# Key-sum row carried by transfers, plain first q,k products, and a listed order of front, scores, outputs and updates

**Profile.** How to read it: one execution, slowest core, us unless ns; L and a number is a source line. 1 busy time by engine, 2 the same in 40 slices (tenths; PEclk the granted TensorE clock), 3 DMA queues, 4 the chain that set the end, 5 groups by cost and what they waited for, 6 DMA issues and landing times.

```text
span 181.5 us, 4825 instructions
## 1 busy us (share of the span) xinstructions
PE 166.9 (92%) x1952; PEld 138.3 (76%) x1952; DVE 119.4 (66%) x319; ACT 71.4 (39%) x147; POOL 75.9 (42%) x88
## 2 busy tenths in 40 slices
PE   0288799999997999999999999999999999999993
PEld 0176698888875878698888988888787788889892
DVE  1799869999999989899796886311808236212210
ACT  2427998715976932601710371025160240000000
POOL 6024730199239417439977852891180200000000
PEclk9999999999999999999999999999999999999999
DMA  5999700000002020020020100010000000000001
GB/s 199 272 415 418 289 4 2 0 2 0 0 4 60 4 60 1 4 60 4 0 61 4 58 5 0 4 58 0 4 4 0 4 0 4 4 0 0 36 22 58
DMA packets 3764, 9.61 MB, mean 53 GB/s; under 512 B 448, under 2 KB 848, under 8 KB 3616
## 3 DMA queue, kind: packets, MB, share of 16 engines
q1 hardware_dynamic: 3456, 8.93, 13.1%
q0 software_dynamic: 144, 0.33, 1.2%
q10 hardware_dynamic: 144, 0.07, 0.2%
HBM read 8.27 MB, written 1.05 MB: 51 GB/s over the span
## 4 chain that ended last, share of the span: by engine, by line
PE 85%; DVE 8%; DMA 3%; ACT 1%; issue 1%; SPq 0%; ACTq 0%
PE bank L651 38%; PE bank L824 15%; PE bank L838 8%; PE bank L835 4%; PE bank L806 3%; DMA work<-x 3%; PE bank L798 2%; PE bank L767 2%; PE bank L815 2%; PE bank L747 2%; PE bank L734 2%; PE bank L736 2%; PE bank L781 1%; DVE xnT L910 1%; DVE stats L890 1%; PE bank L675 1%
## 5 line engine op out<-in xcount | busy, mean ns | idle before, releaser
L824 PE MATMUL bank<-down,mid 128*128 128x256 f32 x128 | 28.9, 380 | 0.0
L824 PEld LDWEIGHTS bank<-down,mid 128*128 128x128 f32 x128 | 24.7, 196 | 2.3
L651 PE MATMUL bank<-xnT,up_p 128*128 128x512 f32 x96 | 25.3, 402 | 0.0
L651 PE MATMUL bank<-xnT,gate_p 128*128 128x512 f32 x96 | 25.1, 400 | 0.0
L651 PE MATMUL bank<-early_p,xnT 128*128 128x512 f32 (+1 forms) x96 | 21.3, 372 | 4.0 <-DVE early_p L959 2.7
L1053 DVE TENSOR_TENSOR mid<-sil,bank 128x512 f32<-128x512 f32 x16 | 10.8, 683 | 18.5 <-PE bank L651 18.1
L651 PEld LDWEIGHTS bank<-early_p,xnT 128*128 128x128 f32 x96 | 16.2, 203 | 6.7 <-DVE early_p L959 3.1
L547 ACT ACTIVATE sil<-bank 128x512 f32<-128x512 f32 x16 | 9.6, 598 | 28.0 <-PE bank L651 22.0
L651 PEld LDWEIGHTS bank<-xnT,gate_p 128*128 128x128 f32 x96 | 17.6, 188 | 3.7
L651 PEld LDWEIGHTS bank<-xnT,up_p 128*128 128x128 f32 x96 | 17.5, 188 | 3.7
L386 POOL TENSOR_TENSOR qz<-phi,zt 128x256 f32<-128x256 f32 x8 | 7.5, 940 | 22.5 <-DVE zt L1061 22.5
(11 more groups left out here) (139 smaller groups left out, 305.0 us busy)
## 6 DMA issues: line engine op xcount, KB each, us to landing
work<-x SPq DMA_DIRECT2D x4, 256.0 KB, 5.9
prob<-w_gu SPq DMA_DIRECT2D x2, 512.0 KB, 9.9
mid<-w_gu SPq DMA_DIRECT2D x2, 512.0 KB, 10.9
down<-w_down SPq DMA_DIRECT2D x1, 1024.0 KB, 13.3
phi<-x SPq DMA_DIRECT2D x4, 256.0 KB, 2.6
out<-phi SPq DMA_DIRECT2D x4, 256.0 KB, 2.0
early<-w_vr SPq DMA_DIRECT2D x1, 528.0 KB, 7.9
early<-w_qk SPq DMA_DIRECT2D x1, 512.0 KB, 3.9
```

Of the source, the lines that this page charges most:

```text
L651: mm = t_.matmul(out_, lhs(a), rhs(b), start=i == 0, stop=i == n - 1)
L824: mm = t_.matmul(place("down", g)[:, 0:HID], mid[:, m, group_cols(g, HT)], down[:, m, :], start=m == 0, stop=m == MC - 1)
```

**Timings so far.**

| what | value |
|---|---|
| median of 3 runs (lowest to highest) | 184.01 us (183.61 to 184.81) |
| profiled execution: time, span | 183.69 us, 181.5 us |
| TensorE matmul busy | 166.9 us (92%) |
| VectorE busy | 119.4 us (66%) |
| ScalarE busy | 71.4 us (39%) |
| GpSimd busy | 75.9 us (42%) |
| chain that ended last, by engine | PE 85%, DVE 8%, DMA 3%, ACT 1% |
| VectorE: a mask of the scores, 128x256 (L1082), x32 | 414 ns each |
| load of x again / store of out, 256 KB, issue to landing | 2.6 us / 2.0 us |

**Task.**

```python
xn = layernorm(x)                          # eps 1e-5
# branch 1: linear attention with decay, 16 heads of 16
q, k, v = xn @ Wq, xn @ Wk, xn @ Wv        # q, k rotated (rope), then phi = elu + 1
beta = clip(sigmoid(xn @ Wg + bg), 0.8, 0.9995)
for t in tokens:                           # per head
    S = S * beta[t] + outer(phi_k[t], v[t])
    z = z * beta[t] + phi_k[t]
    y[t] = (phi_q[t] @ S) / (sum(phi_q[t] * z) + 1e-6)
attn = y @ Wo + bo
# branch 2: top-8 experts of 512 by two key halves, and a gated MLP of 1024
scores, indices = top-8 of the pair sums of two top-8 lists of (xn @ W_q) @ keys
ew = silu(xn . down_embed[indices]) * softmax(scores)
experts = sum_k ew[k] * up_embed[indices[k]]
mlp = (silu(xn @ gate_w) * (xn @ up_w)) @ down_w
out = x + attn + mlp + experts
```

**Change tried.**

- The last row of the key sums, decayed, goes to a tensor in HBM and comes back broadcast to all partitions by two transfers; VectorE adds it. The product with the identity column goes. The key sums are kept undecayed, and the denominator's formula follows.
- The q,k products of chunks 0 and 1 are plain float32 products on a plain copy of x transposed; the later ones stay split.
- The front is a list of its own, with its banks listed. Square roots come in blocks of tiles (0, 1, 2 and 3 together), with epsilon as the bias.
- Scores, masks, outputs, updates, state steps, dot products and weights of a chunk each have their own list of places. From some chunks on, the scores of chunk c+1 stand in the slot of the outputs of chunk c, and updates stand behind outputs. The order of the large products is another too.

```diff
-FRONT = 3
-ORDER_TEXT = """r0 k3 t0 g0 r1 h0 t1 u0 g1 u1 g2 h1 g3 u2 h2 g4 k4 u3 u4 g5 u5 h3 g6 g7 k5 u6 u7 k6 d0 d1 d2 p0 g8 o0 p1 k7 o1
-p2 d3 p3 o2 g9 o3 u8 h4 g10 g11 u9 h5 u10 h6 h7 g12 u11 u12 g13 g14 g15 u13 u14 u15 p4 d4 p5 d5 o4 p6 d6 p7 o5 o6 d7 o7"""
+FRONT_TEXT = "x0 x1 k0 k1 x2 x3 v0 v1 x4 x5 x6 k2 x7 v2 v3 v4 v5 v6 v7"
+FRONT_BANKS = "0 1 2 3 4 5 6 7 0 1 2 3 4 5 6 7 0 1 2"
+ORDER_TEXT = """r0 r1 t0 g0 t1 k3 u0 g1 u1 h0 h1 g2 u2 u3 g3 u4 g4 g5 h2 g6 k4 k5 h3 u5 u6 g7 u7 k6 d0 d1 d2 g8 d3 u8 g9 g10 p0
+u9 u10 p1 g11 o0 g12 k7 u11 p2 u12 p3 o1 g13 h4 h5 g14 u13 g15 u14 o2 u15 h6 h7 o3 p4 d4 d5 p5 o4 d6 p6 o5 p7 d7 o6 o7"""
-Z_AT = (10, 12, 22, 26, 33, 40, 49, 55)
-T_AT = (16, 20, 25, 29, 37, 47, 51, 58)
-MANY_BANKS = 15
+BLOCKS = ((0,), (1,), (2, 3))
+Z_AT = (8, 14, 21, 25, 30, 45, 50, 59)
+T_AT = (16, 19, 25, 30, 37, 49, 56, 64)
+S_AT = (17, 22, 27, 32, 38, 52, 60, 65)
+M_AT = (18, 23, 28, 33, 38, 53, 60, 66)
+Y_AT = (22, 27, 32, 38, 52, 60, 65, 68)
+U_AT = (17, 22, 27, 32, 38, 52, 60, 65)
+V_AT = (17, 22, 27, 32, 38, 52, 60, 65)
+D_AT = (6, 12, 21, 27, 33, 40, 51, 59)
+W_AT = (12, 18, 23, 28, 34, 46, 53, 61)
+MANY_BANKS = 2
...
+def ahead(c):
+    return c >= 1 and S_AT[c] <= Y_AT[c - 1]
...
+            for n in range(len(ORDER)):
+                for T in chunks(S_AT, n):
+                    if T < NG // 2:
+                        sp.wait_ge(S["u_done"], T + 1)
+                        sp.wait_ge(S["tr_done"], T + 1)
+                        sp.dma_start(phi[:, T, :], x[T]).then_inc(S[f"x_again{T}"], 16)
+                for c in chunks(Z_AT, n):
+                    if c < NT - 1:
+                        sp.wait_ge(S["carry_row"], c + 1)
+                        sp.dma_start(carried[c:c + 1, :], carry[P - 1:P, :]).then_inc(S["carry_out"], 16)
+                        sp.wait_ge(S["carry_out"], 16 * (c + 1))
+                        sp.dma_start(carry[:, :], carried[c:c + 1, :].broadcast_to([P, HID])).then_inc(S["carry_ready"], 16)
...
             def queries_keys(t):
-                if t == 0:
+                wait_place_free(pe, "qk", t)
+                if t < 2:
+                    pe.wait_ge(S["qk_in"], 16)
+                    for g in range(2):
+                        pe.wait_ge(S[f"x_plain{g}"], 1)
+                    for k in range(KC):
+                        mm = t_.matmul(place("qk", t)[:], x_plain[:, k, t * P:(t + 1) * P], early_w(WQK)[:, k, :], start=k == 0, stop=k == KC - 1)
+                    mm.then_inc(S["qk_done"], 1)
+                    return
+                if t == 2:
                     pe.wait_ge(S["qk_w_lo"], 1)
...
-                zb = bank[7][:, HID:2 * HID]
-                mm = t_.matmul(zb, con("causal"), phi[:, c, HID:2 * HID], start=True, stop=c == 0)
-                if c >= 1:
-                    mm = t_.matmul(zb, ident[:, P - 1:P].broadcast_to([P, P]), zt[:, (c - 1) % 2], start=False, stop=True)
-                mm.then_inc(S["zc_done"], 1)
+                t_.matmul(bank[7][:, HID:2 * HID], con("causal"), phi[:, c, HID:2 * HID], start=True, stop=True).then_inc(S["zc_done"], 1)
...
-                for c, step in t_steps(n):
-                    if step == 0:
-                        head_transposes(c)
-                    if step == 2:
-                        scores(c)
-                        chunk_update(c)
-                    if step == 4:
-                        outputs(c)
+                for c in chunks(T_AT, n):
+                    head_transposes(c)
+                for c in chunks(S_AT, n):
+                    scores(c)
+                for c in chunks(Y_AT, n):
+                    outputs(c)
+                for c in chunks(U_AT, n):
+                    chunk_update(c)
...
             def key_sums(c):
                 dve.wait_ge(S["zc_done"], c + 1)
-                dve.wait_ge(S["dec_ready"], 1)
                 if c >= 2:
                     dve.wait_ge(S["qz_ready"], c - 1)
-                v.tensor_tensor(zt[:, c % 2].rearrange("p (h d) -> p h d", d=D), bank[7][:, HID:2 * HID].rearrange("p (h d) -> p h d", d=D),
-                                dec[:, c].unsqueeze(2).broadcast_to([P, HEADS, D]), ALU.mult).then_inc(S["zt_ready"], 1)
+                if c == 0:
+                    v.tensor_copy(zt[:, 0], bank[7][:, HID:2 * HID]).then_inc(S["zt_ready"], 1)
+                else:
+                    dve.wait_ge(S["carry_ready"], 16 * c)
+                    v.tensor_tensor(zt[:, c % 2], bank[7][:, HID:2 * HID], carry[:, :], ALU.add).then_inc(S["zt_ready"], 1)
+
+            def carry_row(c):
+                last = slice(P - TILE, P)
+                dve.wait_ge(S["zt_ready"], c + 1)
+                dve.wait_ge(S["dec_ready"], 1)
+                v.tensor_tensor(carry[last, :].rearrange("p (h d) -> p h d", d=D), zt[last, c % 2].rearrange("p (h d) -> p h d", d=D),
+                                dec[last, c].unsqueeze(2).broadcast_to([TILE, HEADS, D]), ALU.mult).then_inc(S["carry_row"], 1)
...
             normalise(1)
+            plain_x(1)
             moments(1)
-            xnT_lo(0)
-            xnT_lo(1)
             variances(1)
-            early_lo()
             moments(2)
             scales(1)
+            early_lo(dve, v)
+            xnT_lo(0)
+            normalise(3)
+            moments(3)
+            xnT_lo(1)
             variances(2)
-            normalise(3)
+            vr_lo(dve, v)
             scales(2)
-            moments(3)
-            vr_lo()
+            rope(0)
+            normalise(5)
+            rope(1)
             xnT_lo(2)
-            variances(3)
-            normalise(5)
             xnT_lo(3)
-            rope(0)
-            scales(3)
+            normalise(7)
             xnT_lo(4)
-            normalise(7)
+            embed_lo(dve, v)
             xnT_lo(5)
+            rope(2)
             xnT_lo(6)
             xnT_lo(7)
-            rope(1)
-            rope(2)
```

More of the change, by code:

```diff
@@ new lines @@
+u9 u10 p1 g11 o0 g12 k7 u11 p2 u12 p3 o1 g13 h4 h5 g14 u13 g15 u14 o2 u15 h6 h7 o3 p4 d4 d5 p5 o4 d6 p6 o5 p7 d7 o6 o7"""
+KINDS = {"k": "qk", "h": "h", "g": "gate", "u": "up", "r": "queries", "t": "routing", "p": "pT", "d": "down", "o": "last", "x": "xT", "v": "v"}
+ORDER = [(KINDS[w[0]], int(w[1:])) for w in ORDER_TEXT.split()]
+FRONT = [(KINDS[w[0]], int(w[1:])) for w in FRONT_TEXT.split()]
+BLOCKS = ((0,), (1,), (2, 3))
+BLOCK_OF = {T: b for b, Ts in enumerate(BLOCKS) for T in Ts}
+Z_AT = (8, 14, 21, 25, 30, 45, 50, 59)
@@ new lines @@
+T_AT = (16, 19, 25, 30, 37, 49, 56, 64)
[7 more added lines that the diff above has]
+MANY_BANKS = 2
+AT = dict(best0=2, best1=7, best_at0=5, best_at1=10, best_pairs=10, mark_pairs=12, indices=13, match_x=19, sums=19, rank_y=(14, 25, 30, 42), prob_mask=(24, 28, 31, 37, 40, 54, 56, 57), pair_sums=5, exponents=5, weigh=17, count_x=18, scale_xw=20, prob=(30, 32, 34, 38, 44, 54, 59, 61), bias=(19, 27, 58, 69), window=13, gate_decay=2, beta_T=4, scan=3, decay_T=5, dec=6, keep=6, scale0=1, scale1=10, gu2_hi=2, gu3_hi=9, gu2_lo=4, gu3_lo=10, feature3=14)
@@ L74, in bank_table @@
+LAG = dict(rope=3, mlp=0, feat=4)
 def bank_table():
     used, bank_of, was = {}, {}, {}
-    for what, b in early_places():
-        bank_of[what], was[what], used[b] = b, used.get(b), what
[L79 to L85, removed]
+    age = {b: b - 100 for b in range(8)}
+    for n, what in enumerate(FRONT + ORDER):
+        m = n - len(FRONT)
+        allowed = (0, 1, 2) if m >= MANY_BANKS else (0, 1, 2, 3, 4, 5, 6) if m >= 0 else (int(FRONT_BANKS.split()[n]),)
+        b = min(allowed, key=lambda b: age[b])
+        age[b] = n
+        bank_of[what], was[what], used[b] = b, used.get(b), what
+        if m < MANY_BANKS:
@@ L86, in bank_table, with before @@
             last = dict(used)
     return bank_of, was, last
+def before(places, n, same=False):
+    return sum(at < n or same and at == n for at in places)
+def ahead(c):
+    return c >= 1 and S_AT[c] <= Y_AT[c - 1]
 BANK_OF, WAS_IN, LAST_EARLY = bank_table()
-BANK7 = [what for n in range(len(ORDER)) for what in [("Z", c) for c in range(NT) if Z_AT[c] == n] + [("U", c) for c in range(NT) if T_AT[c] + 2 == n]]
+BANK7 = [what for n in range(len(ORDER)) for what in [("Z", c) for c in range(NT) if Z_AT[c] == n] + [("U", c) for c in range(NT) if U_AT[c] == n]]
@@ L108, in build @@
     out_g = out.rearrange("a (t p j) d -> p (a t) (j d)", p=P, j=2)
+    carried = nc.dram_tensor("carried", (NT, HID), F32, kind="Internal").ap()
     with ExitStack() as ctx:
@@ L224, in build @@
         qz = sb("qz", [P, HID])
+        spare = sb("spare", [P, 1])
+        eps = sb("eps", [P, 1])
+        carry = sb("carry", [P, HID])
         dec = sb("dec", [P, NT, HEADS])
@@ L256, in group_cols, with chunks @@
             return slice(T * 2 * P + j, (T + 1) * 2 * P - 1 + j, 2)
[L258 to L262, removed]
+        def chunks(places, n):
+            return [c for c, at in enumerate(places) if at == n]
         def place(kind, i):
@@ L272, in wait_read @@
```

(199 more changed lines are left out.)

38 lines of the change are left out of this document (10 added, 28 removed).

**Predicted.** The prediction took TensorE to bound the kernel where the change acts: 184.0 - 3.2 (identity product) - 1.5 (front) - 0.5 (masks) + 0.7 (VectorE) = 179.5 us, with a range of 176.8 to 182.8 us.

**Outcome.** The edit cost 2.8% of the run time.

| | before | after |
|---|---|---|
| median | 183.81 us | 189.25 us |
| ratio, 95% interval | | 1.0285 (1.0241 to 1.0329) |
| profiled execution: time, span | 183.69 us, 181.5 us | 188.34 us, 186.4 us |
| TensorE matmul busy | 166.9 us | 165.2 us |
| first queries product starts | 26.06 us | 27.85 us |

The kernel is slower by 2.9%. Its four runs took 188.34, 188.41, 190.08 and 192.24 us at mean granted clocks of 1.000, 0.999, 0.991 and 0.973; the ratio leaves the last one out.

The account below looks back on a forecast made before the run.

Parts of the forecast that it names:

- TensorE bounds this kernel; time falls by matmul work that goes.: After the front TensorE is busy in nearly every slice; time falls by matmul work and front idle time that go.
- The product with the identity column: Chunks 1 to 7, adding the carried row of key sums: 14 instructions go from TensorE, worth 3.2 us.
- The front: Before the queries at 26.06 us: plain products need no weight split or low parts; 1.5 of 4 us idle gained.
- Masks ahead of the outputs: TensorE waits 1.1 us for masks before outputs; scores a slot earlier save half, 0.5 us.
- VectorE's allowance: Seventh to nineteenth slice, VectorE mostly over 80% busy: seven more multiplications and stricter waits cost 0.7 us.
- the rival that it would stand waiting for transfers: VectorE waits in key sums for second transfer, TensorE waits some 7 us: 186.3 us; slower by over 1% given 0.09.

**Why the prediction was wrong.**

The forecast was 179.5 us, a gain of 4.5 us; the kernel took 189.25 us against 183.81 us, a loss of 5.4 us. The main cause is that TensorE ran out of instructions three times in the slots into which the change packs scores, outputs and updates, for 0.65, 1.07 and 2.56 us, 4.3 us in all (the holes). Shown: with nothing but 28 one-column products put ahead of the first transpose, which shift every later instruction by 112 places and end before x is ready, no hole is left and the kernel takes 183.56 us, 1.001 times the kernel before (0.999 to 1.003). When 32 instructions were put ahead, two holes stood among other instructions of the program, at numbers of the stream again a whole multiple of 256 apart.

The Trainium skill, "Runtime: NRT & Kernel Launch", section "Instruction fetch mechanics", says that an engine's instructions are refilled in blocks of 16 KiB, 256 instructions, while the block before runs. The trace agrees: its instruction transfers are of 16,384 bytes, and the holes are multiples of 256 instructions apart. The Trainium skill says there too that the fetch is hidden because dispatch is slower than the refill; here the measurement differs and decides: TensorE took 256 small instructions in 1.5 us, while from the start of a block's transfer until TensorE went on it took 2.3 to 2.4 us at each of the three holes.

- **"TensorE bounds this kernel; time falls by matmul work that goes."** This is the step that failed. The work did go, but the forecast took TensorE's time as the sum of its products and of waits for other engines. A third limit, the supply of instructions, was not in the sum. It did not bind before: the quickest 256 instructions in a row took 4.43 us there.
- **The product with the identity column, forecast 3.2 us.** It went, and the size fits, but it was not measured alone. The busy time from the queries to the last product fell by 3.5 us, from 149.6 to 146.1 us (150.68 less 1.1 of waiting, 153.77 less 7.7). The order of the products changed with it: with the product gone all the same but scores and outputs in slots of their own, it was 148.5 us, only 1.1 us less than before. How much of the 3.5 us is the product and how much the packing stays open.
- **The front, forecast 1.5 us gained.** Wrong: the queries started 1.8 us later. The square root's table load of 1.28 us had moved behind the first variances, the first tile of x landed 0.86 us later in that execution, the plain products took 0.82 us per instruction and not the 0.45 us taken from later rows (the rows of before had shown that early products are slow: 2.93 us for six split ones at 9.74 us, 1.55 us for six at 26.06 us; the lower clock level is the likely reason, as six split products took 2.93 us too at 136.40 us of a run with the function table loaded early, where the granted clock was 0.50, but the first clock records of the traces of before and after start at 14.6 and 15.6 us, so it is not shown), and the embedding's split stood in VectorE's way for 2.9 us. What the late front cost in the end is not shown. With the table loaded early the queries started 1.0 us earlier, and TensorE still led by 0.86 us at 77 us; longer second and third holes ate that, and the kernel took 190.17 us with mean granted clocks of 0.973 to 0.980. With the embedding's split moved back the queries started 1.8 us earlier, 0.5 us of it was left at 60 us, and the kernel took 190.82 us.
- **Masks ahead of the outputs, forecast half of 1.1 us.** That wait went altogether, but others came: for the scaled queries of GpSimd, 1.6 us, and smaller ones. Without the holes TensorE waits 3.4 us behind the front, where it waited 1.1 us before.
- **VectorE's allowance, 0.7 us, and the rival that it would stand waiting for transfers.** It never waited for the carried row. The rival foretold the direction (186.3 us, with some 7 us of waiting of TensorE) by a mechanism that did not occur: that TensorE waited 7.7 us is luck, as 4.3 us of it are the holes.

So without the holes the change is worth nothing: 3.5 us less busy time against 1.8 us of front and 2.3 us of new waits. The holes add 4.3 us to that; the span of the profiled executions grew by 4.9 us. Some executions add half clock: with 32 instructions put ahead and with the function table loaded early the granted clock stood at 0.50, the lower level of 1.2 GHz, for 3.3 and 6.7 us right behind a hole of 1.6 and 2.8 us. In the changed kernel's slower executions only the means were recorded (0.991 with 190.08 us, 0.973 with 192.24 us). They need not come from holes: the profiled execution with the 28 products had a mean of 0.991 from half clock in its front, and no hole.

The Trainium skill, "ScalarE: Activation LUTs", section "What ACT_TABLE_LOAD costs", gives about 1283 ns for such a load; the trace agrees with 1.28 us.

**What to carry to other kernels.**

Count the instructions of a dense stretch, not only its microseconds: packing small products into one slot made 256 instructions pass in 1.5 us instead of 4.4, and then an idle engine with no semaphore to blame may be waiting for its program. A hole inside a group of like instructions is the sign; shifting the stream by some harmless instructions tells it from a wait for data, and such fillers must themselves cost nothing (28 small products took 1.5 us, 112 instructions of two semaphore waits each 12 us). Follow a gain of the front by the start times of the same product in both kernels: of 1.0 us 0.86 us was left at 77 us, of 1.8 us only 0.5 us at 60 us, as VectorE did the work moved out of the front right behind it and TensorE waited there.

**What the runs showed of the hardware.**

- TensorE went on 1.2 to 1.5 us after an instruction transfer had ended, at each of the twelve holes of this kind, in five kernels. What starts a transfer the records do not show: the one for record 1217 began at 75.84 us, well into its block.
- Data may delay an instruction transfer: the one at 133.75 us, with 342 KB moved in the 3 us before it, started 2.2 us after the first instruction of the block then running, and TensorE stood for 2.56 us, the longest hole; the one at 107.03 us, with no data before it, started 0.75 us after. Whether the row's broadcast or the store of out delayed it, or either, was not tried.
- Half clock stood right behind a hole in two traces, 152.1 to 155.4 us and 135.7 to 142.4 us, and not behind holes of 2.56 and 2.86 us in two others (granted clock 1.00); three traces have half clock in the front, ahead of any hole. So a hole may cost twice, but that it is the cause is not shown.
- The embedding's split on VectorE took 2.93 us while GpSimd split other weights from 20.46 to 22.92 us, and an equal split of 128x1024 took 1.23 us at 11.78 us. Moved to 29.42 us, where GpSimd ran nothing, the embedding's split took 1.22 us.
